# Three edits together: preset causal masks for score tiles 1 to 4, the last gather behind the last send, and the late transposed copies on ScalarE

**Profiler page.** How to read it: one execution, slowest core, us unless ns; L and a number is a source line. 1 busy time by engine, 2 the same in 40 slices (tenths; PEclk the granted TensorE clock), 3 DMA queues, 4 the chain that set the end, 5 groups by cost and what they waited for, 6 DMA issues and landing times.

```text
span 153.0 us, 3529 instructions
## 1 busy us (share of the span) xinstructions
PE 135.6 (89%) x1267; PEld 89.9 (59%) x1267; DVE 102.2 (67%) x345; ACT 66.4 (43%) x147; POOL 57.2 (37%) x86
## 2 busy tenths in 40 slices
PE   5778999999999888887889998889999999999980
PEld 5765555666677566664554575644444446666770
DVE  0089959877788988996899998122322327489971
ACT  0429868673464693624571412133534442221200
POOL 7976704442144000024100071777787774000000
PEclk9999999999999999999999999999999999999998
DMA  4999999999999999960466000244333222896007
GB/s 107 193 245 385 386 349 298 298 311 313 311 242 318 317 308 299 345 233 3 120 181 183 4 0 4 71 110 106 105 93 90 78 66 77 283 417 265 0 2 240
DMA packets 36151, 29.65 MB, mean 194 GB/s; under 512 B 4534, under 2 KB 34522, under 8 KB 36134
## 3 DMA queue, kind: packets, MB, share of 16 engines
q1 hardware_dynamic: 32664, 25.50, 56.1%
q0 software_dynamic: 1200, 3.00, 7.2%
q10 hardware_dynamic: 2270, 0.93, 2.6%
HBM read 22.14 MB, written 7.63 MB: 195 GB/s over the span
## 4 chain that ended last, share of the span: by engine, by line
DVE 28%; PE 27%; issue 15%; POOL 10%; DMA 10%; ACT 4%; SPq 2%; POOLq 1%; DVEq 0%; ACTq 0%
PE bank L519 23%; POOL slot_room L488 7%; DMA x_sb<-in_x 5%; PE bank L522 4%; DMA w_sb<-parts 3%; POOL parts L500 3%; DVE w_sb L1466 3%; ACT pT_room L933 2%; DVE w_sb L1467 2%; DMA parts<-kT,partrow 2%; DVE best L1286 2%; DVE onehot L1440 2%; DVE rowmax L1221 1%; DVE score L1280 1%; DVE probs_room L1487 1%
## 5 line engine op out<-in xcount | busy, mean ns | idle before, releaser
L462 POOL TENSOR_TENSOR kroom<-kT,rowmask 128x448 f32<-128x448 f32 x16 | 14.6, 933 | 16.1 <-PE bank L519 15.0
L488 POOL DMA_INDIRECT slot_room<-token_rows,token x16 | 16.4, 1025 | 8.7 <-issue 4.3
L1445 DVE TENSOR_TENSOR ctxT_room<-ctxT_room,bank 128x128 f32<-128x128 f32 x16 | 4.6, 288 | 20.3 <-ACT ctxT_room L1101 20.2
L519 PE MATMUL bank<-w_sb,kroom 128*64 128x256 f32 x128 | 17.4, 391 | 0.7 <-ACT kroom L933 0.4
L519 PE MATMUL bank<-hT,kT 128*128 128x448 f32 x32 | 13.1, 547 | 0.0
L519 PE MATMUL bank<-ob_hi,onehot 128*128 128x256 f32 x49 | 12.7, 296 | 0.3 <-DVE onehot L1440 0.3
L933 ACT ACTIVATE pT_room<-bank 128x512 f32<-128x512 f32 x16 | 8.7, 593 | 8.0 <-PE bank L522 7.9
L519 PE MATMUL bank<-ob_lo,onehot 128*128 128x256 f32 x49 | 12.0, 282 | 0.0
L1221 DVE TENSOR_REDUCE rowmax<-bank 128x8 f32<-128x448 f32 x16 | 9.4, 619 | 3.7 <-PE bank L519 3.7
L483 POOL TENSOR_TENSOR kroom<-eoh,entry_split 128x256 bf16<-128x256 bf16 x8 | 5.2, 674 | 17.5 <-DVE eoh L1310 14.7
L522 PE MATMUL bank<-ident,probs_room 128*128 128x128 f32 x80 | 11.0, 278 | 0.7 <-DVE kT L315 0.7
(11 more groups left out here) (160 smaller groups left out, 278.0 us busy)
## 6 DMA issues: line engine op xcount, KB each, us to landing
w_sb<-in_L_ffn_w SPq DMA_DIRECT2D x32, 256.0 KB, 5.2
w_sb<-in_L_ffn_w SPq DMA_DIRECT2D x8, 512.0 KB, 6.5
parts<-rows SPq DMA_DIRECT2D x1, 3584.0 KB, 16.3
w_sb<-parts SPq DMA_DIRECT2D x3, 1024.0 KB, 7.0
x_dram<-x_sb SPq DMA_DIRECT2D x4, 224.0 KB
token_rows<-rows SPq DMA_DIRECT2D x4, 224.0 KB
probs_room<-x_dram SPq DMA_DIRECT2D x1, 896.0 KB, 6.5
x_sb<-in_x SPq DMA_DIRECT2D x2, 256.0 KB
```

The costliest lines, as they stand in the source:

```text
L462: pool.tensor_tensor(sbv(kblk[:, t % 2, c, :], "p (b h k) -> p b h k", b=2, h=HPR), src.unsqueeze(2).to_broadcast([P, 2, HPR, S]), rowmask ...
L488: pool.indirect_dma_start(out=gathered[:, i, :], out_offset=None, in_=token_rows, in_offset=bass.IndirectOffsetOnAxis(ap=token[:, i:i + 1] ...
L519: return nc.tensor.matmul(out_, lhsT, rhs, start=start, stop=stop, **kw)
L1445: nc.vector.tensor_tensor(hid[:, i % 2, :], hid[:, i % 2, :], bank[UP_BANK][:, F:2 * F], ALU.mult).then_inc(hid_ready, 1)
```

**Starting point.**

- median of 3 runs: 155.17 us
- the profiled execution: its time: 154.76 us
- its span in the trace: 153.0 us
- granted TensorE clock, mean: 0.997
- busy: TensorE, VectorE, ScalarE, GpSimd: 89%, 67%, 43%, 37% of the span
- the chain that ended last: VectorE, TensorE, issue, GpSimd, DMA: 28%, 27%, 15%, 10%, 10%
- ScalarE copy out of PSUM, 128x512 f32, mean of 16: 593 ns
- ScalarE table load: 1.28 us
- GpSimd indirect DMA, from one start to the next: 1.32 us
- gathers, issue to landing, median of 16: 3.1 us

**Reference program.**

```python
def reference(x, ctx_512, g_xattn, g_ffn, Wq, Wkv_expand, Wout, gate_w, gate_bias,
              w1, w2, w3, shared_gate, shared_up, shared_down):
    # attention on h = layernorm(x); k, v = split(ctx @ Wkv_expand.T)
    scores = einsum('bhqd,bhkd->bhqk', qh, kh) * 0.25
    scores = where(tril, scores, finfo.min)
    out = einsum('bhqk,bhkd->bhqd', softmax(scores), vh)
    x = x + tanh(g_xattn[0]) * (out.reshape(b, sq, H) @ Wout.T)
    # experts on h2 = layernorm(x)
    topk_idx, topk_w = gate(h2)             # sigmoid, 2 of 4 groups, then 4 of 32, weights sum to 2
    buf = zeros((32, 64, 256)).at[flat_e, slot].set(repeat(h2, 4), mode='drop')
    h = silu(buf @ w1) * (buf @ w3)
    y = (h @ w2)[flat_e, slot] * topk_w     # summed over the 4 choices
    shared = silu(h2 @ shared_gate) * (h2 @ shared_up) @ shared_down
    return x + tanh(g_ffn[0]) * (y + shared)
```

**Patch.** For tiles 1 to 4 TensorE leaves out the two mask matmuls. ScalarE copies the mask into each bank instead as soon as VectorE has subtracted out of it (a new semaphore `half_raw` tells of the first bank), and it does so ahead of the exponential of the tile before; TensorE waits for both copies. The reload of ScalarE's table for the logarithm and the exponential moves from turn 1 to turn 4. The gather of pair 15 is issued behind the send of pair 8 and no longer ahead of the send of pair 7. For pairs 12 to 15 ScalarE and not VectorE copies the transposed hidden tile out of PSUM.

```diff
--- before.py
+++ after.py
@@ -256,6 +256,7 @@
         stats2_ready, rows_h = sem("stats2_ready"), sem("rows_h")
         h2T_done, h2T_copied, logits_done, gexp_ready = sem("h2T_done"), sem("h2T_copied"), sem("logits_done"), sem("gexp_ready")
         eoh_ready, pos_done, placed = sem("eoh_ready"), sem("pos_done"), sem("placed")
+        half_raw, mask_preset = sem("half_raw"), sem("mask_preset")
         ev_ready, split_ready, exp_read = sem("ev_ready"), sem("split_ready"), sem("exp_read")
         coh_ready, entries_done, tokens_ready = sem("coh_ready"), sem("entries_done"), sem("tokens_ready")
         rows_weighed = sem("rows_weighed")
@@ -270,9 +271,11 @@
         NWARM = 28
         NWAIT = 1
         NIDENT, NEPS = 2, 3
+        MASKED_BY_ACT = range(1, 5)
         NCONST = 25
         NSENT = 9
         AHEAD = 9
+        BY_ACT = 12
         COH_STEP = 2
         PARTS = [(0, 2), (2, 4), (4, 6), (6, NC)]
 
@@ -509,8 +512,9 @@
                 gather(i)
             for i in range(NSENT):
                 send(i)
-                if AHEAD + i < NPAIR:
+                if AHEAD + i < NPAIR - 1:
                     gather(AHEAD + i)
+            gather(NPAIR - 1)
 
 
         @block.tensor
@@ -614,13 +618,15 @@
                     wait_job(pe, "q", 0, 0)
                     wait_job(pe, "q", 0, 1)
                     pe.wait_ge(zero_tile, 2)
+                elif t in MASKED_BY_ACT:
+                    pe.wait_ge(mask_preset, 2 * t)
                 else:
                     pe.wait_ge(probs_raw, t)
                 if t == NT // 2:
                     wait_job(pe, "q", 1, 0)
                     wait_job(pe, "q", 1, 1)
                 pe.wait_ge(kblk_ready, HC * (t + 1))
-                for r in range(P // ROWS):
+                for r in range(0 if t in MASKED_BY_ACT else P // ROWS):
                     mm(bank[S_BANK + r][:, 0:HPC * S], ident_bf[:, :], causal[:, :, :].rearrange("p h k -> p (h k)"), True, False)
                 for c in range(HC):
                     for r in range(P // ROWS):
@@ -628,7 +634,8 @@
                         for b in range(2):
                             q0 = t * TT + b * S
                             last = mm(bank[S_BANK + r][b * BP:(b + 1) * BP, c * HPR * S:(c + 1) * HPR * S], qT[part, c, q0:q0 + BP],
-                                      kblk[part, t % 2, c, b * HPR * S:(b + 1) * HPR * S], False, c == HC - 1)
+                                      kblk[part, t % 2, c, b * HPR * S:(b + 1) * HPR * S], False, c == HC - 1,
+                                      skip_group_check=t in MASKED_BY_ACT)
                 last.then_inc(scores_done, 1)
 
             def transpose_probs(t):
@@ -1015,7 +1022,14 @@
                                                 ACT.Exp, scale=-1.0)
                 last.then_inc(gexp_ready, 1)
 
+            def preset_mask(t):
+
+                for r in range(P // ROWS if t in MASKED_BY_ACT else 0):
+                    act.wait_ge((half_raw, probs_raw)[r], t)
+                    copy(bank[S_BANK + r][:, 0:HPC * S], causal[:, :, :].rearrange("p h k -> p (h k)")).then_inc(mask_preset, 1)
+
             def exp_scores(t):
+                preset_mask(t + 1)
                 act.wait_ge(probs_raw, t + 1)
                 nc.scalar.activation(probs[:, t % 2, :, 0:S], probs[:, t % 2, :, 0:S], ACT.Exp, scale=SCALE).then_inc(probs_ready, 1)
 
@@ -1044,7 +1058,7 @@
                     nc.scalar.preload_act_table_set("exp_and_others")
                     act.wait_ge(g_in, 32)
                     nc.scalar.activation(tg_sb[:, :], g_sb[:, :], ACT.Tanh).then_inc(gates_done, 1)
-                if i == 1:
+                if i == 4:
                     nc.scalar.preload_act_table_set("natural_log_exp_and_others")
                 if first:
                     copy_h2T(0, 3)
@@ -1099,6 +1113,12 @@
                 if i >= 2:
                     act.wait_ge(hidT_done, i - 1)
                 nc.scalar.activation(hid[:, i % 2, :], bank[UP_BANK][:, 0:F], ACT.Silu).then_inc(silu_done, 1)
+
+            def copy_hidT(i):
+                if i >= BY_ACT:
+                    act.wait_ge(hidT_done, i + 1)
+                    act.wait_ge(ob_done, i - 1)
+                    copy(hidT[:, i % 2, :], bank[HIDT_BANK][:, 0:P]).then_inc(hidT_copied, 1)
 
             def weigh(i):
 
@@ -1121,6 +1141,8 @@
                     copy_xgT(i)
                 if 1 <= i <= NPAIR:
                     silu(i - 1)
+                if 2 <= i < NPAIR + 2:
+                    copy_hidT(i - 2)
                 if 3 <= i:
                     weigh(i - 3)
             for n in (1, 3):
@@ -1227,8 +1249,7 @@
                 for c in range(HC):
                     ins = nc.vector.tensor_tensor(probs[:, t % 2, c * HPC:(c + 1) * HPC, 0:S], heads[c],
                                                   rowmax[:, c * HPC:(c + 1) * HPC].unsqueeze(2).to_broadcast([P, HPC, S]), ALU.subtract)
-                    if c == HC - 1:
-                        ins.then_inc(probs_raw, 1)
+                    ins.then_inc(probs_raw if c == HC - 1 else half_raw, 1)
                     turn(routing)
 
             def normalise(t, routing):
@@ -1445,6 +1466,8 @@
                 nc.vector.tensor_tensor(hid[:, i % 2, :], hid[:, i % 2, :], bank[UP_BANK][:, F:2 * F], ALU.mult).then_inc(hid_ready, 1)
 
             def copy_hidT(i):
+                if i >= BY_ACT:
+                    return
                 dve.wait_ge(hidT_done, i + 1)
                 if i >= 2:
                     dve.wait_ge(ob_done, i - 1)
```

**Predicted.** TensorE was taken to set the attention's pace, and its short wait to limit the expert stage's gain. 155.17 us less 0.5 us (attention) and 0.25 us (expert stage) gave 154.4 us, range 153.7 to 155.2 us.

**After the run.** The kernel now needs 0.9% less time.

The kernel after takes 153.86 us (153.63 to 154.34, 10 runs) beside 155.25 us (154.8 to 156.74, 10 runs); the ratio is 0.991, with a 95% interval of 0.9889 to 0.9932, that is 1.06 to 1.72 us less. The profiled execution took 153.85 us, with a span of 152.1 us and a granted clock of 0.999.

A forecast was written before the change was run, and what follows sets the result against it.

The forecast's parts named there:

- TensorE sets the attention's pace, and a mask is worth up to 0.47 us a tile: Attention: TensorE runs without a gap worth naming; leaving out the masks gains at most 0.47 us in each of four tiles.
- Two copies of 0.5 us fit on ScalarE: Attention, steady turn: ScalarE's copies, 0.5 us per bank, end before scores at 40.5 us; exponential ends near 41.1 us.
- Net 0.5 us: tile 1 loses 0.4 us, tile 2 comes out even, tiles 3 and 4 gain 0.4 to 0.5 us each: Attention: the first copies end at 26.1 us, delaying tile 1's scores; later tiles gain, about 0.5 us net reaching the end.
- Of 1.5 us on VectorE only 0.25 us reaches the end, since TensorE waits no longer than that: Expert stage: earlier parts and three copies less, about 0.2 us each; TensorE waited only 0.26 us before the last combine.
- The late gather lands near 130 us, before its rows are wanted: Expert stage: the moved gather was to land near 130 us, before its rows are wanted.
- The parts come 1.32 us earlier, of which VectorE can use 0.97 us: Expert stage: the moved gather lets the last send go 1.32 us earlier; VectorE had waited 0.97 us for those parts.
- one way to a slower kernel: Attention: copies before the exponential delay transposes some 0.4 us in each of four masked tiles, to 156.5 us; slower 0.05.

**Why the prediction's direction held and its gain was too small.**

The forecast was 154.4 us, a gain of 0.5 us in the attention and 0.25 us in the expert stage; measured were 153.86 us beside 155.25 us, a gain of 1.39 us by the medians (1.06 to 1.72 us). The main cause is the mask work that left TensorE, whose place ScalarE's copies took in time that ScalarE had idle. With ScalarE's mask copies and the moved table reload alone the kernel took 154.37 us beside 155.37 us (0.9933, 0.9907 to 0.9958), with the two edits of the expert stage alone 155.04 us (0.9968, 0.9946 to 0.9989).

- **TensorE sets the attention's pace, and a mask is worth up to 0.47 us a tile.** Held. In the steady turn, from the start of tile 3's scores to that of tile 4's, the step fell from 4.91 to 4.53 us. It is 0.38 us and not 0.47 us, as the scores started 1.06 us behind the start of the projection ahead of them, and the masks had started 0.96 us behind it.
- **Two copies of 0.5 us fit on ScalarE.** Held. A copy took 548 ns (median of 8) and the two 0.99 to 1.08 us together; in the steady turn they end at 40.17 us and the scores start at 40.47 us. The Trainium skill, "ScalarE: Activation LUTs", section "What ACT_TABLE_LOAD costs", gives 186 ns and 0.833 ns per element and lane for an activation with immediate operands; for 448 elements that is an estimate of 559 ns, and the trace agrees with 548 ns.
- **Net 0.5 us: tile 1 loses 0.4 us, tile 2 comes out even, tiles 3 and 4 gain 0.4 to 0.5 us each.** This is the mis-sized term; it measured 0.77 us. The steps from the start of one tile's scores to that of the next changed by +0.23, -0.24, -0.37, -0.38 and -0.01 us for tiles 1 to 5. Tiles 3 and 4 gained slightly less than forecast; the miss lies in the first two tiles. Tile 1 lost about half of what was forecast. Counted from the row maximum of tile 0, the forecast had the two copies end at 4.4 us; they began 0.1 us earlier than assumed and ended at 4.18 us, and the scores started at 4.23 us, where they had started at 4.00 us before. Tile 2 was put at nothing without a reason. There TensorE waited 0.17 us for the copies, where before the change 0.41 us lay between the end of its work ahead and the scores, with the masks in that time. With tile 1's mask left on TensorE, tile 1's step between row maxima was 5.06 us and not 5.28 us, and the next one stayed at 5.20 us.
- **The reload of ScalarE's table was not priced at all.** The gain hangs on it: with the whole change but the reload back in its old turn the kernel took 154.63 us beside 155.76 us (0.9946, 0.9921 to 0.9971), and the third step between row maxima was 5.23 us in place of 4.78 us, since the 1.28 us load pushed the copies of the transposed probabilities back: they started 11.57 us behind the first row maximum and not 11.11 us. Before the change that load stood in idle time, with 0.73 us left behind it; the mask copies of 1.02 us used that up.
- **Of 1.5 us on VectorE only 0.25 us reaches the end, since TensorE waits no longer than that.** Held in kind: 0.33 us by the traces before and after, and 0.3 to 0.5 us by the times with the two edits of the expert stage alone. The size is uncertain, as the same stretch varied by 0.28 us among four profiles with these edits. And the edits don't do the same in it. With the gather moved alone the kernel took 155.17 us beside 155.37 us (0.9993, 0.9974 to 1.0011), and TensorE still waited 0.26 us before the last combine. VectorE ran into a wait for TensorE's own result at pair 13, and from there to the last one-hot tile it worked without a gap, so that only a copy less could shorten that stretch. With the copies moved alone (155.07 us, 0.9983, 0.9966 to 1.0) that wait was gone, with the parts landing as late as ever. The intervals of the two overlap, so it is this wait that tells them apart, and not the times.
- **The late gather lands near 130 us, before its rows are wanted.** Half missed. It was issued at 126.37 us and landed 4.2 us later, near 130.6 us, ahead of TensorE's transposes of its rows at 133.00 us. But VectorE wanted them from 128.99 us on, to match the weights, and stood idle for 1.70 us until 130.69 us. That cost little, as VectorE had stood idle 1.34 us there before as well: its next product started 0.36 us later, counted from the first gather. TensorE shows no wait from 128 us to its end.
- **The parts come 1.32 us earlier, of which VectorE can use 0.97 us.** Missed in size. Counted from the first gather, the additions began 39.48 us later before and 38.95 us later after, 0.53 us earlier. The transfers were issued 1.57 us earlier by the same count, but the first took 5.9 us to land and not 4.9 us. As VectorE's earlier start had no use, this changed nothing in the time; that these two misses left the sum alone is due to TensorE's short wait, which bounded the gain.

The forecast named one way to a slower kernel: the copies in front of the exponential hold up the transposes by some 0.4 us in every masked tile. A delay showed in the first alone, of 0.23 us; in the steady turn the exponential ended at 41.05 us and its transposes started at 41.39 us.

**What to carry to other kernels.**

Work moved from the engine that sets the pace to one with idle time costs that idle time: look for what else stood in it (here a table load of 1.28 us that had been free), and move that too. Where two engines end a stage almost together, an earlier start for one of them can be lost at the next wait for the other, as VectorE's was at pair 13; there only work taken out behind that wait took TensorE's last wait away. Cut two traces at a repeated instruction and compare the steps, where a single span carries the jitter of its start.

**What the runs showed that was not expected.**

- The first row maximum starts anywhere from 21.72 to 22.83 us in the eight profiled executions, though nothing ahead of it was changed; the profiled execution before was the earliest. The spans of before and after differ by 0.9 us, the stretches from the first row maximum to the end (153.0 - 21.72 and 152.1 - 21.97) by 1.15 us, which lies inside the measured 1.06 to 1.72 us. What the medians give beyond it, up to 1.39 us, stands in no stretch of these two traces.
- With the table reload back in its old turn, the exponential ahead of it ended at 32.46 us, the load took 1.28 us from 32.47 us, and the next copy started at 33.77 us, 0.02 us behind it. The Trainium skill, "ScalarE: Activation LUTs", section "What ACT_TABLE_LOAD costs", counts 1283 ns for the load and about 1380 ns of draining for a switch. The trace agrees with the first figure and shows nothing of the second; here the trace decides.
- The first transfer of the parts took 4.9 to 5.0 us to land in the three profiles with the old order of the gathers and 5.7 to 5.9 us in the five with the last gather behind the last send; in the kernel after, the gather that ran beside it took 4.2 us to land, where the median before was 3.1 us and the longest 4.9 us. That the two slow each other is one reading; it was not tested by itself.
